# A decoder layer on eight cores: r quarters in pairs, their parts copied into place

## The chip, the cores and the metric

One Trainium2 chip, all eight cores. Each core works on its own 8 of the 64 sequences and holds all weights; nothing passes between cores. The time is device microseconds of the slowest core.

## The reference

One post-norm decoder layer on x of 64 x 128 x 256, in float32:

```python
x = layernorm(x + attn(x))          # 16 heads of 64, with a learned bias by distance
x = layernorm(x + xattn(x, ctx))    # 16 heads of 16, causal
x = layernorm(x + moe(x))           # 8 experts of 128, top 2
```

The change touches the first attention's learned bias. There

```python
R = (X @ Wr + br).reshape(b, t, h, nb)          # nb = 10 basis functions for each head
D = where(valid, b_nd[:, clip(d, 0, maxlen-1)], 0)   # d = t - p
extra = einsum('bhtn,ntp->bhtp', R, D)
logits = Q @ K / 8 + causal + extra
```

so for each token and head ten numbers weight ten functions of the distance.

## The kernel before, in words

A core's 8 sequences are 4 groups of two (N2 = 256 tokens). A group's first attention has 8 slots of two heads each for both sequences (half "A"), its cross attention 8 slots (half "B"); the halves run A0, A1, B0, A2, B1, A3, B2, B3, which makes 64 slots. Step t of the loop takes slot t + 1 through the mask (VectorE), the exponentials (ScalarE), the reciprocal (VectorE) and the normalising (GpSimd), and turns slot t on TensorE (L802), whose copy VectorE brings back to SBUF. Score products come for two slots at a time (SCORE, L787), and so do the weighted sums (WEIGH).

All other work is a list of items such as K/1@2 (item K, part 1, group 2), which the table STEPS (L52 to L144) puts into steps, in three parts: in odd steps VectorE and ScalarE take the first part ahead of the slot's mask and exponentials, in even steps behind them; the second part follows, then VectorE's prob copy and reciprocal (and TensorE's turn), then the third part. Every engine goes through the table in that order and takes its share of each item, and each engine's queue is in order, so a wait holds all that stands behind it. SP issues all transfers in the table's order: weight loads (TW, TC), inputs (TX, LDX), bias writes (BW) and bias reads (BR), stores (ST). The results of TensorE go through three banks in rotation (BANK, free_bank, L561).

Most products are made three times (helper `three`, L570 to L574): operands are split into a rounded high part and a low rest, and high x high, low x high and high x low are added in PSUM.

The r part. A quarter R/n@g is the r of four heads for a group: 40 numbers (RW) a token. Wr comes from the host with its columns written three times for each quarter, so a quarter's product has 120 rows (R3): six multiplies of 128*120 by 256 columns (L671). ScalarE adds br and evicts to r_f (L904). Under RS, VectorE builds the operand r_st in two instructions (L1056, L1058): rows 0 to 39 and 80 to 119 the rounded high part, rows 40 to 79 the low rest. Two bias products follow for each quarter (C, L683), which multiply r_st with the Toeplitz constant toep; VectorE subtracts them from the mask into c_s (L1067), SP writes c_s to DRAM (BW, L502) and reads it back askew (BR, L491), which gives the bias tile that the slot's mask adds. Of the 16 quarters the first two (R/0@0 and R/1@0) are made directly from unsplit operands (L590); all other quarters wait for the split of Wr (SPLIT/0) and of x (XS).

Of the kernel before, what the change touches and what calls it, by code (L numbers as in the profile page):

```python
# [111 lines left out]
    47: ("SCORE", "", ""),  # L112
    48: ("", "GX@1 VX@2 GA@1 GATE@1 WEIGH", ""),
    49: ("SCORE WP/0@3", "", "GT@1 WP/1@3"),
    50: ("", "WPN@3 WPT@3 FC/0@1", "WEIGH"),
    51: ("LN1@3 TX/7@0 FC/1@1 GB/0@1 SCORE", "GB/1@1", "X1T@3"),
    52: ("FC/2@1 X1L@3 WEIGH HG/0@1", "CS@3", "HG/1@1 GB/2@1"),
    53: ("SCORE QX@3", "HG/2@1 FC/3@1", ""),
    54: ("MO/0@1 WEIGH KX@3", "", ""),
    55: ("GB/3@1 HG/3@1 MO/1@1 SCORE", "", "MO/2@1"),  # L120
    56: ("MO/3@1 WEIGH", "MON@1", ""),
    57: ("MOT@1 WO@2 WON@2 SCORE WOT@2", "LN2@2 VX@3", "ST@1 X2T@2 X2L@2"),
    58: ("LN3@1 WEIGH", "", ""),
    59: ("SCORE", "RT@2", ""),
    60: ("GA@2", "FC/0@2 GX@2 GATE@2 FC/1@2 WEIGH", "FC/2@2 GT@2"),
    61: ("", "SCORE GB/0@2", ""),
    62: ("WO/0@3 HG/0@2 GB/1@2", "WEIGH", ""),
    63: ("", "WON/0@3 HG/1@2 WOT/0@3 FC/3@2 GB/2@2", "LN2/0@3"),
    64: ("MO/0@2", "GB/3@2 WEIGH HG/2@2 X2T/0@3", "MO/1@2 HG/3@2"),
    65: ("X2L/0@3", "WON/1@3", ""),  # L130
    66: ("WOT/1@3", "WO/1@3 RT/0@3 MO/2@2 MO/3@2", ""),
    67: (
        "GX/0@3 LN2/1@3 GX/1@3",
        "FC/0@3 X2T/1@3 FC/1@3 MON@2 GA/0@3 GATE/0@3",
        "X2L/1@3 GT/0@3 RT/1@3 FC/2@3 GB/0@3 FC/3@3",
    ),
    68: (
        "HG/0@3 GB/1@3 FC/4@3 GA/1@3",
        "MO/0@3 GATE/1@3 GB/2@3 GT/1@3 FC/5@3 ST@2 MOT@2 HG/1@3 FC/6@3 GB/3@3 HG/2@3 MO/1@3 GB/4@3 GB/5@3 "
        "HG/3@3 HG/4@3 FC/7@3 ST/0@3",  # L140
        "GB/6@3 HG/5@3 HG/6@3 MO/2@3 ST/1@3 LN3@2 GB/7@3 HG/7@3 MON/0@3 MOT/0@3 MO/3@3 MO/4@3 MON/1@3 "
        "MO/5@3 MOT/1@3 MO/6@3 MO/7@3 LN3/0@3 LN3/1@3",
# [31 lines left out]
def decoder_kernel(nc, x, x_t, ctx_t, wq, bq, wk, wv, wproj, bproj, wr, br, b_diag,  # L174
# [50 lines left out]
    with ExitStack() as es:  # L225
# [21 lines left out]
        bq_s = sb("bq_s", HD // P)
        br_s = sb("br_s", 4)
# [1180 lines left out]
```

## Time and profile before

| | us |
|---|---|
| median of 3 runs | 347.68 (345.5 to 347.77) |
| profiled execution, whole time | 345.83 |
| its span on the slowest core | 344.0 |
| spans of all cores | 340.0 to 344.0 |

The span runs from the first to the last instruction of the slowest core; 1.8 us lie around it. Rows name a line of the kernel, an engine and an operation with its tiles. PE is TensorE's multiply, PEld its weight load, DVE VectorE, ACT ScalarE, POOL GpSimd, SPq the queue of SyncE. Multiplies are pipelined: each shows 0.28 us, though a stream of them starts one every 0.12 us.

### The profile page before, as it was taken

How to read it: one execution, taken by the hardware profiler on the slowest of the kernel's cores; microseconds unless marked ns; L12 is line 12 of the kernel's file. 1: busy time of each engine (PE TensorE's matmuls, PEld its weight loads, DVE VectorE, ACT ScalarE, POOL GpSimd, SP SyncE). 2: the span in 40 equal slices, each digit the busy share in tenths (PEclk: the TensorE clock that was granted, in tenths of full speed). 3: DMA queues.
4: the chain of work that ended last, by engine and by line, in shares of the span. 5: the costliest groups of instructions: out<-in, count | busy, mean ns of one | idle time of the engine just before them, and what ended most of it. 6: DMA issues, size and time to landing. Idle time of an engine off the chain costs nothing.

```text
span 344.0 us, 8488 instructions; the slowest of 8 cores (340.0 to 344.0 us)
## 1 busy us (share of the span) xinstructions
PE 317.1 (92%) x2852; PEld 286.8 (83%) x2852; DVE 236.5 (69%) x978; ACT 203.0 (59%) x692; POOL 123.6 (36%) x137
## 2 busy tenths in 40 slices
PE   0599989998899999999999999999999998999993
PEld 0488879888788889899889999999788986888993
DVE  0566767746767587668765855686867678887675
ACT  2566677646585467567555877358548973791210
POOL 2025343211422434343222333533423833346222
PEclk9899999999999999999999999999999999999999
DMA  6857886854441022641110223042000000100001
GB/s 155 273 186 172 256 221 202 229 152 148 95 112 58 8 68 92 164 148 31 48 51 0 92 71 89 33 135 94 23 0 3 2 1 2 33 0 2 1 2 61
DMA packets 19031, 30.19 MB, mean 88 GB/s; under 512 B 2230, under 2 KB 8886, under 8 KB 18990
## 3 DMA queue, kind: packets, MB, share of 16 engines
q1 hardware_dynamic: 18990, 29.67, 30.4%
q8 instruction: 23, 0.38, 0.5%
q14 instruction: 18, 0.15, 0.2%
HBM read 19.96 MB, written 9.70 MB: 86 GB/s over the span
## 4 chain that ended last, share of the span: by engine, by line
PE 59%; DVE 10%; issue 9%; DMA 9%; POOL 6%; ACT 5%; SPq 1%; DVEq 0%; POOLq 0%; ACTq 0%
PE ps_f L572 8%; PE ps_f L573 7%; PE ps_f L574 7%; PE ps_t L802 7%; PE ps_mo L642 6%; PE ps_s L787 5%; PE ps_mo L628 5%; POOL prob L1358 5%; DMA k_t<-in_wq 3%; ACT prob L937 3%; PE ps_av L825 3%; PE ps_av L831 3%; DMA bias_scratch<-c_s 2%; PE ps_f L716 2%; DMA x<-in_wpj_t 2%
## 5 line engine op out<-in xcount | busy, mean ns | idle before, releaser
L937 ACT ACTIVATE prob<-prob,low 128x128 f32<-128x128 f32 x256 | 99.6, 391 | 62.2 <-DVE low L1250 61.8
L1358 POOL TENSOR_TENSOR prob<-prob,inv 128x512 f32<-128x512 f32 x64 | 67.9, 1061 | 142.6 <-DVE inv L1259 142.6
L1270 DVE COPY prob_t<-ps_t 128x512 f32<-128x512 f32 x64 | 44.0, 687 | 21.1 <-PE ps_t L802 19.2
L937 ACT ACTIVATION_READ_ACCUMULATOR prob<-prob,low 128x1 f32 x256 | 48.0, 188 | 0.0
L802 PE MATMUL ps_t<-const,prob 128*128 128x128 f32 x256 | 40.3, 280 | 5.9 <-POOL prob L1358 5.4
L802 PEld LDWEIGHTS ps_t<-const,prob 128*128 128x128 f32 x256 | 28.2, 140 | 12.5 <-POOL prob L1358 9.6
L1250 DVE CUSTOM_DVE_ANT_0 prob<-ps_s,const 128x128 f32<-128x128 f32 x128 | 29.5, 285 | 4.0 <-PE ps_s L787 3.7
L1250 DVE CUSTOM_DVE_ANT_0 prob<-ps_s,bias 128x128 f32<-128x128 f32 x128 | 29.3, 285 | 4.2 <-PE ps_s L787 3.7
L642 PE MATMUL ps_mo<-wp_s,at 128*128 128x256 f32 x128 | 29.3, 381 | 0.0
L1067 DVE TENSOR_TENSOR c_s<-const,ps_f 128x512 f32<-128x512 f32 x32 | 21.6, 678 | 8.7 <-DMA bias_scratch<-c_s 4.5
L642 PEld LDWEIGHTS ps_mo<-wp_s,at 128*128 128x128 f32 x128 | 23.7, 190 | 3.3
L572 PE MATMUL ps_f<-x_t_hi,wfc_s_hi 128*128 128x256 f32 (+1 forms) x80 | 23.2, 290 | 0.0
L573 PE MATMUL ps_f<-x_t_lo,wfc_s_hi 128*128 128x256 f32 (+1 forms) x80 | 22.3, 279 | 0.0
L574 PE MATMUL ps_f<-x_t_hi,wfc_s_lo 128*128 128x256 f32 (+1 forms) x80 | 22.3, 278 | 0.0
L1250 DVE DVE_READ_ACCUMULATOR2_ANT low<- 128x1 f32 x256 | 21.1, 83 | 0.0
L572 PE MATMUL ps_f<-wv_s_hi,xt_hi 128*128 128x256 f32 x64 | 19.0, 297 | 0.0
L787 PE MATMUL ps_s<-kx,qx 32*128 32x128 f32 x256 | 18.6, 283 | 0.3 <-DVE kx L1094 0.3
L787 PE MATMUL ps_s<-k_t,qkv 64*128 64x128 f32 x256 | 18.6, 285 | 0.0
L572 PE MATMUL ps_f<-xt_hi,wq_s_hi 128*128 128x256 f32 x60 | 17.9, 299 | 0.5 <-ACT qkv L881 0.5
L831 PE MATMUL ps_av<-prob_t,vx 128*32 128x128 f32 x256 | 17.1, 276 | 1.0 <-DVE prob_t L1270 1.0
L573 PE MATMUL ps_f<-wv_s_lo,xt_hi 128*128 128x256 f32 x64 | 18.0, 281 | 0.0
L787 PEld LDWEIGHTS ps_s<-kx,qx 32*128 32x128 f32 x256 | 15.5, 186 | 2.9 <-issue 1.5
(192 smaller groups left out, 893.0 us busy)
## 6 DMA issues: line engine op xcount, KB each, us to landing
bias_scratch<-c_s SPq DMA_DIRECT2D x32, 264.0 KB, 2.9
bias<-bias_scratch SPq DMA_DIRECT2D x32, 256.0 KB, 4.3
raw<-in_x_t SPq DMA_DIRECT2D x4, 256.0 KB, 4.3
at<-in_wv SPq DMA_DIRECT2D x2, 512.0 KB, 5.3
raw<-in_ctx_t SPq DMA_DIRECT2D x4, 256.0 KB, 4.7
xn<-in_x SPq DMA_DIRECT2D x4, 256.0 KB, 4.0
wp_s<-in_wproj SPq DMA_DIRECT2D x2, 512.0 KB, 6.9
x<-in_wfc_t SPq DMA_DIRECT2D x4, 256.0 KB, 4.5
```

Of the source, the lines that this page charges most:

```text
L572: nc.tensor.matmul(out_ap, stationary(0), moving(0), start=first, stop=False)
L573: nc.tensor.matmul(out_ap, stationary(0), moving(1), start=False, stop=False)
L574: return nc.tensor.matmul(out_ap, stationary(1), moving(0), start=False, stop=last)
L642: last = nc.tensor.matmul(MOB[:, n * E:(n + 1) * E], at[:, c * N2 + n * T:c * N2 + (n + 1) * T], wp_s[:, c * E:(c + 1) * E], start=c == 0, ...
L787: last = nc.tensor.matmul(S[(k + j) % 2][:, h * T:(h + 1) * T], lhs, rhs, start=True, stop=True)
L802: last = nc.tensor.transpose(TP[:, h * T:(h + 1) * T], prob[k % 2][:, h * T:(h + 1) * T], ident[:, :])
L831: last = nc.tensor.matmul(AV[32 * hb:32 * hb + 32, c * T:(c + 1) * T], vx[:, col:col + 32], rhs, start=h % 2 == 0, stop=h % 2 == 1)
L937: nc.scalar.activation(p[:, h * T:(h + 1) * T], p[:, h * T:(h + 1) * T], ACT.Exp, bias=low[k % 2][:, h:h + 1], scale=-1.0, accum_out=total ...
L1067: nc.vector.tensor_tensor(c_s[n % 2][:, 0:4 * T].rearrange("p (h t) -> p h t", h=4), cmask[:, :].unsqueeze(1).to_broadcast([P, 4, T]), F[: ...
L1250: nc.vector.tensor_tensor_reduce(prob[k % 2][:, h * T:(h + 1) * T], S[k % 2][:, h * T:(h + 1) * T], add, 1.0, 3.0e38, ALU.add, ALU.min, lo ...
L1270: nc.vector.tensor_copy(prob_t[k % 2][:, :], TP[:, :]).then_inc(prob_out[kind], 1)
L1358: nc.gpsimd.tensor_tensor(p, p, inv[k % 2][:, :].unsqueeze(2).to_broadcast([P, 4, T]), ALU.mult).then_inc(normed[kind], 1)
```

## The change

Two quarters are computed at a time. R/0@g and R/1@g are now pairs (in group 0 only R/2, since the first two quarters stay direct), each a product of 80 rows with Wr's columns once. ScalarE evicts the pair with br added and rounded to a high part, VectorE takes the rest from the same bank to a low part (`r_parts`, two buffers). RS of these quarters is no longer VectorE's: SP copies high, low and high rows (40 rows of 256 numbers each) by three transfers to the three places in r_st, and C waits for all three (`r_in`). A bank that held a pair is free when VectorE's low part is done. Wr is loaded in two pieces: the direct quarters' columns three times as before, and two more copies' worth for the split (TC/9); the direct items read it through `wr_raw`, the split through `source`. br gets two more columns, one for each kind of pair. SP's RS waits for the pair's low part and for the bias products that last used the buffer. The whole table STEPS is written anew; some of its lines, and the code:

```diff
@@ -51,95 +51,95 @@
...
-    -1: ("SPLIT/6@0 BR/2@0 XS@1 TC/4@0 BW/4@0 K/2@0 BR/3@0 SCORE", "Q/2@0 C/5@0 BW/5@0 TW/8@0", "TX/2@0 V/0@0"),
-    0: ("", "BR/4@0 RS/3@0 BR/5@0 Q/3@0", ""),
...
-    8: ("SPLIT/13@0 TW/16@0 V/1@1 RS/3@1", "R/3@1", "WEIGH SPLIT/14@0 SPLIT/15@0"),
-    9: ("", "SCORE K/2@1 BR/4@1 BR/5@1 WP/0@0 TX/3@0 SPLIT/16@0 TW/17@0", ""),
...
-    18: ("", "WPN@1 WP/1@1 WPT@1 R/2@2 WEIGH C/2@2 LN1@1", ""),
...
-    25: ("WO@0 WON@0 WOT@0 BR/4@2 BW/6@2", "SCORE BR/5@2 K/2@2 LN2@0", "LDX@2 Q/3@2 X2L@0 QX@1 X2T@0 C/7@2"),
-    26: ("XS@3 WEIGH", "BW/7@2 K/3@2", ""),
-    27: ("RT@0 BR/6@2 GX@0 SCORE BR/7@2", "V/1@2", "GA@0 R/0@3 Q/0@3"),
-    28: ("", "GATE@0", "WEIGH"),
-    29: ("", "SCORE V/2@2 BW/0@3 RS/0@3", "KX@1"),
...
-    34: ("WPN@2 WPT@2 FC/0@0 BR/0@3 LN1@2 FC/1@0", "GB/0@0 WEIGH X1L@2", "BW/3@3 X1T@2 FC/2@0 C/2@3"),
-    35: ("SCORE HG/0@0", "BW/4@3 BR/1@3 K/0@3", ""),
...
-    38: ("C/4@3", "FC/3@0 WEIGH V/0@3", ""),
...
+    -1: ("SPLIT/7@0 TC/6@0 BR/3@0 C/4@0 BR/4@0 BW/5@0 SCORE", "Q/2@0 XS@1 V/0@0", "K/2@0"),
...
+    8: ("C/4@1 SPLIT/13@0 TW/15@0 SPLIT/14@0", "RS/3@1 BR/2@1 XS@2 WEIGH C/5@1", ""),
+    9: ("Q/2@1 SCORE WP/0@0", "SPLIT/15@0 WP/1@0", "BR/3@1 BW/4@1 C/6@1 R/0@2"),
...
+    18: ("WPN@1 WP/1@1 BR/0@2", "WPT@1 RS/2@2 R/1@2 WEIGH", ""),
...
+    25: ("SCORE WO@0 Q/2@2 WON@0 Q/3@2 WOT@0 K/2@2", "RS/3@2 LN2@0", "QX@1 X2T@0"),
+    26: ("BW/5@2", "C/6@2 X2L@0 WEIGH", ""),
...
+    28: ("R/0@3 GA@0 K/3@2", "RS/0@3", "WEIGH"),
+    29: ("", "BR/6@2 SCORE Q/0@3 C/0@3", ""),
...
+    35: (
+        "WPT@2 FC/0@0 FC/1@0 C/3@3 LN1@2 FC/2@0 GB/0@0 RS/2@3 TX/6@0 R/1@3 FC/3@0 HG/0@0 BW/2@3 BW/3@3 "
+        "TX/7@0 X1L@2 BR/1@3 X1T@2 SCORE",
...
@@ -239,13 +239,13 @@
-        wr_s = pair("wr_s", KC * 4 * R3)
+        wr_s = pair("wr_s", KC * 4 * RW)
-        br_s = sb("br_s", 4)
+        br_s = sb("br_s", 6)
@@ -262,6 +262,7 @@
+        r_parts = [sb(f"r_parts{j}", 2 * N2, F32R) for j in range(2)]
@@ -365,6 +370,19 @@
+        def r_count(it):
+            return it[1] if it[2] == 0 else 2 * it[2] + 1 + it[1]
+        def r_pair_of(it):
+            return r_count(it) - 2
+        def wait_r_copied(eng, quarters):
+            eng.wait_ge(r_in[0], 48 * ((quarters - 1) // 2))
+            eng.wait_ge(r_in[1], 48 * ((quarters - 2) // 2))
@@ -409,7 +427,7 @@
-        split_w = whole(wr, wr_s, 4 * R3, 1.0)
+        split_w = [(wr, [t[:, :].rearrange("p (k h r) -> p k h r", k=KC, h=2) for t in wr_s], 1.0)]
@@ -435,6 +453,16 @@
+        def wr_raw():
+            return at[:, 0:KC * 8 * RW].rearrange("p (k n) -> p k n", k=KC)
+        def source(n):
+            if n:
+                return stage(n)
+            return at[:, 0:KC * 8 * RW].rearrange("p (k h r) -> p k h r", k=KC, h=2)[:, :, :, 2 * RW:4 * RW]
@@ -466,6 +494,10 @@
+                if n == 0:
+                    sp.dma_start(wr_raw()[:, :, 0:2 * R3], wr.rearrange("(k p) n -> p k n", p=P)[:, :, 0:2 * R3]).then_inc(ld_w[0], 16)
+                    return
@@ -503,7 +535,10 @@
-                    sp.dma_start(br_s[0:R3, :], br[:, :]).then_inc(ld_br, 16)
+                    sp.dma_start(br_s[0:R3, 0:4], br[:, :]).then_inc(ld_br, 16)
+                elif n == 9:
+                    sp.dma_start(wr_raw()[:, :, 2 * R3:8 * RW],
+                                 wr.rearrange("(k p) n -> p k n", p=P)[:, :, 2 * R3 + 2 * RW:2 * R3 + 4 * RW]).then_inc(ld_wr2, 16)
@@ -534,6 +569,15 @@
+                    elif what == "RS" and 4 * g + n >= 2:
+                        q = 4 * g + n
+                        sp.wait_ge(r_low, q // 2)
+                        need(sp, pe["C"], 2 * (q - 1))
+                        rows = slice((n % 2) * RW, (n % 2 + 1) * RW)
+                        for d, part in enumerate((0, 1, 0)):
+                            sp.dma_start(r_st[n % 2][d * RW:(d + 1) * RW, :].bitcast(F32),
+                                         r_pair[(q // 2 - 1) % 2][part][rows, :].bitcast(F32)).then_inc(r_in[n % 2], 16)
@@ -563,7 +607,13 @@
-                    te.wait_ge(ev[w], BANKED[w] * g + m + 1)
+                    if w == "R":
+                        if r_count(users[b]) < 2:
+                            te.wait_ge(ev["R"], m + 1)
+                        else:
+                            te.wait_ge(r_low, r_pair_of(users[b]) + 1)
+                    else:
+                        te.wait_ge(ev[w], BANKED[w] * g + m + 1)
@@ -587,7 +637,7 @@
-                        last = nc.tensor.matmul(F[0:R3, 0:N2], stage(0)[:, k, n * R3:(n + 1) * R3],
+                        last = nc.tensor.matmul(F[0:R3, 0:N2], wr_raw()[:, k, n * R3:(n + 1) * R3],
@@ -668,9 +718,10 @@
+                    h = 1 if g == 0 else n
-                        last = three(F[0:R3, 0:N2],
-                                     lambda a: wr_s[a][:, (k * 4 + n) * R3:(k * 4 + n + 1) * R3],
+                        last = three(F[0:2 * RW, 0:N2],
+                                     lambda a: wr_s[a][:, (k * 2 + h) * 2 * RW:(k * 2 + h + 1) * 2 * RW],
@@ -678,7 +729,10 @@
-                    te.wait_ge(ev_rs, 4 * g + hb + 1)
+                    if 4 * g + hb < 2:
+                        te.wait_ge(ev_rs, hb + 1)
+                    else:
+                        te.wait_ge(r_in[hb % 2], 48 * ((4 * g + hb) // 2))
@@ -855,7 +909,9 @@
-                nc.scalar.activation(high, stage(n), ACT.Copy, scale=f).then_inc(w_hi, 1)
+                if n == 0:
+                    act.wait_ge(ld_wr2, 16)
+                nc.scalar.activation(high, source(n), ACT.Copy, scale=f).then_inc(w_hi, 1)
@@ -897,8 +953,18 @@
-                    act.wait_ge(pe["R"], 4 * g + n + 1)
-                    need(act, ev_rs, 4 * g + n)
+                    act.wait_ge(pe["R"], r_count(it) + 1)
+                    if r_count(it) >= 2:
+                        j = r_pair_of(it)
+                        if j == 0:
+                            act.wait_ge(br_set, 2)
+                        elif j >= 2:
+                            wait_r_copied(act, 2 * j)
+                        c = 5 if g == 0 else 4 + n
+                        nc.scalar.activation(r_pair[j % 2][0], F[0:2 * RW, 0:N2], ACT.Identity,
+                                             bias=br_s[0:2 * RW, c:c + 1]).then_inc(ev["R"], 1)
+                        return
+                    need(act, ev_rs, n)
@@ -999,6 +1065,11 @@
+                dve.wait_ge(ld_br, 16)
+                by_pair = br_s[:, 0:4].rearrange("p (a b) -> p a b", b=2)
+                nc.vector.tensor_copy(br_s[0:2 * RW, 4:6], by_pair[0:2 * RW, :, 1]).then_inc(br_set, 1)
+                dve.wait_ge(br_set, 1)
+                nc.vector.tensor_copy(br_s[0:RW, 4:6], by_pair[0:RW, :, 0]).then_inc(br_set, 1)
@@ -1046,7 +1117,16 @@
-                elif what == "RS":
+                elif what == "R" and r_count(it) >= 2:
+                    dve.wait_ge(ev["R"], r_count(it) + 1)
+                    if g == 0:
+                        dve.wait_ge(br_set, 2)
+                    hi, lo = r_pair[r_pair_of(it) % 2]
+                    c = 5 if g == 0 else 4 + n
+                    nc.vector.scalar_tensor_tensor(out=lo, in0=F[0:2 * RW, 0:N2], scalar=br_s[0:2 * RW, c:c + 1], in1=hi.bitcast(F32),
+                                                   op0=ALU.add, op1=ALU.subtract).then_inc(r_low, 1)
+                elif what == "RS" and 4 * g + n < 2:
```

## Rows read from the trace of the kernel before

**Rows 1.** The page: busy us, share of the span and instructions of each engine.
```profile
PE 317.1 (92%) x2852; PEld 286.8 (83%) x2852; DVE 236.5 (69%) x978; ACT 203.0 (59%) x692; POOL 123.6 (36%) x137
```

**Rows 2.** Windows of the slowest core: busy us by engine, granted clock, DMA share, GB/s.
```profile
10.00:20.00 10.00, 6.50 (x22) 4.79 (x21) 5.39 (x12) 5.37 (x10) 0.00 (x0) 0.83 0.67 218
70.00:80.00 10.00, 10.00 (x81) 9.09 (x77) 4.33 (x15) 4.34 (x13) 1.40 (x1) 1.00 0.52 142
140.00:150.00 10.00, 10.00 (x86) 9.19 (x87) 5.09 (x20) 5.46 (x19) 3.17 (x5) 1.00 0.78 203
160.00:170.00 10.00, 9.89 (x106) 8.80 (x103) 7.85 (x35) 6.58 (x28) 3.12 (x3) 1.00 0.01 2
```

**Rows 3.** The page: the chain that ended last, share of the span by engine.
```profile
PE 59%; DVE 10%; issue 9%; DMA 9%; POOL 6%; ACT 5%; SPq 1%; DVEq 0%; POOLq 0%; ACTq 0%
```

**Rows 4.** Waits: who waited for whom; us in total, times, longest us.
```profile
PEld ps_t L802 <- POOL prob L1358: 9.6, 18, 1.5
...
PE ps_t L802 <- POOL prob L1358: 5.4, 9, 1.3
...
PE ps_f L683 <- DVE r_st L1058: 0.5, 1, 0.5
```

**Rows 5.** Timeline of TensorE at an r quarter: start us, us, instruction.
```profile
50.69 0.28 PE L574 MATMUL ps_f<-xt_hi,wk_s_lo 128*128 128x256 f32 x1
...
51.41 0.28 PE L574 MATMUL ps_f<-xt_hi,wr_s_lo 128*120 128x256 f32 x1
```

**Rows 6.** Groups by line and form, VectorE: busy us, mean ns.
```profile
L1058 DVE SCALAR_TENSOR_TENSOR r_st<-r_f,const,r_st 120x256 fp32r<-120x256 f32 x16 | 7.8, 490 | 0.6
L1056 DVE TENSOR_SCALAR r_st<-r_f,const 120x256 fp32r<-120x256 f32 x16 | 7.1, 445 | 2.9 <-ACT r_f L904 2.7
```

**Rows 7.** Groups by line and form, ScalarE: busy us, mean ns.
```profile
L937 ACT ACTIVATE prob<-prob,low 128x128 f32<-128x128 f32 x256 | 99.6, 391 | 62.2 <-DVE low L1250 61.8
...
L927 ACT ACT_TABLE_LOAD x7 | 9.0, 1283 | 4.0 <-PE ps_f L574 3.9
L937 ACT ACT_TABLE_LOAD x6 | 7.7, 1283 | 0.1
L904 ACT ACTIVATE r_f<-ps_f,br_s 120x256 f32<-120x256 f32 x16 | 7.5, 469 | 6.9 <-PE ps_f L574 3.2 <-DVE r_st L1058 2.0 <-DMA br_s<-in_br 1.6
```

**Rows 8.** Timeline of SP: start us, us on the queue, one issue.
```profile
23.39 0.32 SPq L491 DMA_DIRECT2D bias<-bias_scratch  x1
```

**Rows 9.** Waits of SP's queue: us in total, times, longest us.
```profile
SPq L353 <- DVE c_s L1067: 120.1, 27, 20.1
```

**Rows 10.** DMA issues: KB each, median us from issue to landing.
```profile
bias<-bias_scratch SPq DMA_DIRECT2D x32, 256.0 KB, 4.3
...
out<-xn SPq DMA_DIRECT2D x3, 256.0 KB, 2.2
...
at<-in_wr SPq DMA_DIRECT2D x1, 480.0 KB, 6.9
...
out<-y SPq DMA_DIRECT2D x2, 128.0 KB, 1.7
...
x<-in_wg_t SPq DMA_DIRECT2D x1, 8.0 KB, 5.4
```

**Rows 11.** Score products (L787): duration ns min/median/max, first and last start us.
```profile
L787 PE MATMUL ps_s<-k_t,qkv x256: 272/272/374, 28.5 to 235.5; 64*128 64x128 f32 x128
...
L787 PE MATMUL ps_s<-kx,qx x256: 270/270/372, 103.6 to 303.4; 32*128 32x128 f32 x128
```

**Rows 12.** The chain that ended last, in order of time: start us, us, what.
```profile
4.11 11.12 DMA k_t<-in_wq
...
25.15 5.17 DMA raw<-in_x_t
...
30.70 0.28 DVE prob L1250
...
35.57 1.09 PE ps_s L787 x16
```

More of the change, by code:

```diff
@@ L53 @@
     -7: (
-        "XS@0 TX/0@0 SPLIT/0@0 TW/0@0 TC/2@0 R/0@0 TC/0@0 TC/1@0 TW/1@0 TC/3@0 TW/2@0 CONST/0@0 TW/3@0 "
-        "TW/4@0 RS/0@0 SPLIT/1@0 RS/1@0",
-        "R/1@0 TW/5@0 TW/6@0 CONST/1@0 SPLIT/2@0",
-        "",
-    ),
[53 rows of a table removed]
[L112 to L136, printed above, removed]
-    68: (
[L138 to L142, printed above, removed]
+        "TC/0@0 TW/0@0 TC/9@0 SPLIT/0@0 TX/0@0 TC/1@0 TC/2@0 XS@0 TW/1@0 R/0@0 TW/2@0 TC/3@0",
@@ new lines @@
+        "RS/0@0 CONST/0@0 SPLIT/1@0 TW/3@0 R/1@0",
+        "TW/4@0 SPLIT/2@0 TW/5@0",
+    ),
[46 rows of a table added]
+    ),
+    36: ("MO/0@0 GB/1@0 GB/2@0", "WEIGH BW/4@3", ""),
+    37: ("CS@2 SCORE V/0@3 HG/1@0", "GB/3@0", ""),
+    38: ("Q/1@3 C/4@3 RS/3@3 HG/2@0 WEIGH", "BR/2@3 Q/2@3", "MO/1@0"),
+    39: ("", "C/5@3 SCORE", "BR/3@3 V/1@3 K/1@3"),
+    40: ("", "WEIGH MO/2@0 HG/3@0", "BR/4@3"),
+    41: ("SCORE C/6@3", "K/2@3", "WON@1"),
+    42: ("BW/5@3 WO@1 WEIGH WOT@1", "MO/3@0", "BW/6@3 MON@0"),
+    43: ("SCORE", "LN2@1 Q/3@3 BR/5@3", "C/7@3 BW/7@3"),
@@ new lines @@
+    44: ("MOT@0 X2L@1 BR/6@3", "K/3@3 WEIGH", ""),
+    45: ("X2T@1 BR/7@3", "V/2@3 SCORE LN3@0 QX@2", ""),
+    46: ("KX@2", "ST@0 V/3@3", "WEIGH"),
+    47: ("", "SCORE RT@1", ""),
+    48: ("CS@3 LDX@3 VX@2", "WEIGH", ""),
+    49: ("", "SCORE GX@1 WP/0@3 GA@1 GATE@1", ""),
+    50: ("WP/1@3 WEIGH WPN@3", "WPT@3 GT@1 LN1@3 FC/0@1", "FC/1@1 GB/0@1 HG/0@1"),
+    51: ("", "SCORE GB/1@1", "X1T@3"),
+    52: ("FC/2@1 WEIGH", "X1L@3", ""),
+    53: ("", "FC/3@1 SCORE", "KX@3 HG/1@1"),
+    54: ("WEIGH GB/2@1 HG/2@1 MO/0@1 QX@3", "", "MO/1@1"),
@@ new lines @@
+    55: ("GB/3@1 SCORE HG/3@1 MO/2@1", "", "MO/3@1"),
+    56: ("MON@1 WEIGH", "", "MOT@1 WON@2"),
+    57: ("WOT@2 WO@2", "SCORE VX@3 LN2@2 ST@1", "X2T@2"),
+    58: ("WEIGH X2L@2", "LN3@1", ""),
+    59: ("GX@2", "SCORE RT@2", ""),
+    60: ("FC/0@2 FC/1@2 GA@2 GATE@2", "", "WEIGH GT@2"),
+    61: ("", "SCORE GB/0@2", "HG/0@2 GB/1@2"),
+    62: ("", "WON/0@3 ST@2 WOT/0@3 WO/0@3 FC/2@2 WEIGH", ""),
+    63: ("LN2/0@3 FC/3@2 HG/1@2 ST/0@3", "GB/2@2 MO/0@2 ST/1@3", "X2T/0@3 GB/3@2 X2L/0@3"),
+    64: ("", "WEIGH HG/2@2 MO/1@2", "HG/3@2"),
@@ new lines @@
+    65: ("WON/1@3", "WOT/1@3", "RT/0@3 LN2/1@3 WO/1@3"),
+    66: ("MO/2@2", "", ""),
+    67: ("", "MO/3@2 GA/0@3 X2T/1@3 X2L/1@3 FC/0@3", "GATE/0@3 RT/1@3 GX/0@3 FC/1@3 GX/1@3 GT/0@3 GA/1@3"),
+    68: (
+        "FC/2@3 GB/0@3 HG/0@3 FC/3@3 GATE/1@3 MON@2 GB/1@3 HG/1@3 FC/4@3 FC/5@3 MOT@2 GT/1@3 GB/2@3 "
+        "MO/0@3 GB/3@3",
+        "MO/1@3 HG/2@3 GB/4@3 FC/6@3 HG/3@3 LN3@2 MO/2@3 GB/5@3 HG/4@3 GB/6@3 MO/3@3 HG/5@3 FC/7@3 MO/4@3 "
+        "HG/6@3 GB/7@3 MON/0@3 MO/5@3 MO/6@3",
+        "HG/7@3 MOT/0@3 MON/1@3 MOT/1@3 LN3/0@3 LN3/1@3 MO/7@3",
@@ L297, in decoder_kernel @@
         hg_hi, hg_lo = [hg[0], hg[1], x2_t[0]], [hg[2], x2_t[1]]
+        r_pair = [(t[0:2 * RW, 0:N2], t[0:2 * RW, N2:2 * N2]) for t in r_parts]
         S = [ps("ps_s0"), ps("ps_s1")]
@@ L321, in decoder_kernel @@
         c_split, c_split_lo = sem("c_split"), sem("c_split_lo")
-        r_rounded, ev_rs = sem("r_rounded"), sem("ev_rs")
+        br_set = sem("br_set")
+        r_rounded, ev_rs, r_low = sem("r_rounded"), sem("ev_rs"), sem("r_low")
+        r_in = [sem(f"r_in{j}") for j in range(2)]
         x1t_hi, x2t_hi = sem("x1t_hi"), sem("x2t_hi")
@@ L336, in decoder_kernel @@
         bias_r = [sem(f"bias_r{k}") for k in range(8)]
-        ld_const, ld_br, ld_bq, ld_toep = sem("ld_const"), sem("ld_br"), sem("ld_bq"), sem("ld_toep")
+        ld_const, ld_br, ld_wr2, ld_bq, ld_toep = sem("ld_const"), sem("ld_br"), sem("ld_wr2"), sem("ld_bq"), sem("ld_toep")
         ld_wp, ld_wo, ld_bproj, pad_set = sem("ld_wp"), sem("ld_wo"), sem("ld_bproj"), sem("pad_set")
@@ L989, in split_low @@
                 dve.wait_ge(w_hi, n + 1)
-                nc.vector.scalar_tensor_tensor(out=low_part, in0=stage(n), scalar=f, in1=high.bitcast(F32), op0=ALU.mult,
+                nc.vector.scalar_tensor_tensor(out=low_part, in0=source(n), scalar=f, in1=high.bitcast(F32), op0=ALU.mult,
                                                op1=ALU.subtract).then_inc(w_lo, 1)
```

74 rows, old and new, of the table STEPS are left out of this document.

## Prediction

> **What bounds the kernel now.** I read the page's busy line first: TensorE is busy 92% of the span, VectorE 69%, ScalarE 59%, GpSimd 36% [rows 1]. A share of busy time is a mean, so next the windows: in the last three TensorE is busy 10.00, 10.00 and 9.89 of 10 us at the full clock (granted 1.00, the 2.4 GHz level), while VectorE and ScalarE lie between 4 and 8 [rows 2]. Then the chain that ended last: 59% of it is TensorE, 10% VectorE, 9% DMA, 6% GpSimd, 5% ScalarE [rows 3]. Then the waits: after the first weights have come, TensorE's longest are the softmax turns, which wait for GpSimd's normalised tile: 5.4 us on the multiplies and 9.6 us in 18 places on the weight loads, out of 64 turns. The bias product waited only 0.5 us, once, for its r operand [rows 4]. So from about 18 us on TensorE's instruction stream is the bound, with some 18 steps of 64 in which the softmax chain ends later than the stream.
>
> **The part that is removed.** One r quarter is six multiplies with 256 columns. In the stream they start 0.12 us apart: from the last multiply of the K item to the sixth of the quarter it is 51.41 - 50.69 = 0.72 us [rows 5]. VectorE's rounding rows count 16 quarters [rows 6], two of them direct, so 14 go through these six multiplies; a shorter row count in PSUM (80 for 120) changes nothing, as 256 columns still pass. The change keeps the two direct quarters and makes 7 pairs out of the 14: 7 x 0.72 = 5.0 us less on TensorE. In steps that wait for the softmax chain anyway the shorter stream buys nothing: 18 of 64, so I take 5.0 x 46/64 = 3.6 us (ends: 5.0 and 0).
>
> VectorE loses 14 x (0.445 + 0.490) = 13.1 us of rounding and gains 7 x 0.49 = 3.4 us for the pair's low part, priced by the same kind of instruction [rows 6]: 9.7 us less. The low part now stands at R's place and waits there for ScalarE, which in even steps has four exponentials ahead of it; each such instruction takes 0.39 us [rows 7], so some 1 to 1.6 us a pair, 7 to 11 us of waiting in all, about what it gave up. I cost this at nothing; the 30% idle time of VectorE covers it, and without that cover each pair would push one mask back by 1 to 1.6 us. ScalarE loses 7 x 0.47 = 3.3 us of evictions. By the new table the four FC items of group 0 stand in one step, with no exponential between them, so I count 11 table loads where there are 13, 2 x 1.28 us [rows 7]; ScalarE is 5% of the chain, so nothing is taken, 2.6 us is the end.
>
> The Trainium skill ("ScalarE: Activation LUTs", What ACT_TABLE_LOAD costs) prices a switch at about 2.66 us, as a drain comes on top of the load. By that the two loads would be worth 5.3 us of ScalarE's time instead of 2.6; the rows show 1.28 us for the load alone, and the sum takes nothing for either.
>
> **The part that is added.** Fourteen quarters are no longer built in place: SP issues three copies of 40 rows (40 KB each), 42 in all, on its one in-order queue. An issue takes 0.32 us [rows 8], 13.4 us in all; SP waited 120 us for bias products alone [rows 9], so its own time is covered. What matters is (a) the landing and (b) what stands behind a waiting copy: the next bias write or read, the next weight load, and through them a mask.
>
> (a) No row shows a copy from SBUF to SBUF. The nearest are the stores of 128 and 256 KB, 1.7 and 2.2 us, and against them the bias reads, 4.3 us, and 8 KB of gate weights that needed 5.4 us in the load phase [rows 10]. So size is not what small transfers pay for, the queue ahead of them is. I take 2.2, and keep 1.7 and 5.4. From the pair's first multiply to the operand in place: 0.72 + 0.47 + 0.49 + 3 x 0.32 + 2.2 = 4.8 us, against some 2.1 us now. A step lasts (302.3 - 28.5) / 62 = 4.4 us: 32 score pairs, two steps each, the first begun at 28.5, the last 1.1 us before its last multiply at 303.4 [rows 11, 12]. In the new table most bias products stand two or more steps behind their copies. Three do not: R/0@3 in step 28 with C/0@3 in 29; RS/3@1 in step 8, which SP reaches only behind TW/15@0, with C/6@1 in 9; RS/3@2 in 25, behind BR/4@2, with C/6@2 in 26. Those steps lie near 73, 148 and 161 us, where the DMA engines are busy 0.52, 0.78 and 0.01 of the time [rows 2]. I give each 4.8 - 4.4 = 0.4 us on TensorE: +1.3 us.
>
> The Trainium skill ("DMA: Bandwidth & Descriptors", Rules for kernel authors) speaks against the form: many small transfers are to be joined into one, as under 64 KB one pays mostly overhead. Read strictly, three overheads would be paid where I put three issues and one landing; that is priced, from rows, among the rivals.
>
> (b) BR/2@1 stands behind RS/3@1 and BR/1@2 behind RS/2@2, which waits for R/1@2 of the same step. Two WP products of 16 multiplies each stand ahead of the turn that needs BR/2@1; I take nothing, and the slower rival carries the rest.
>
> **The head.** The first direct products wait for the load of wr, 480 KB, 6.9 us from issue to landing [rows 10], and the first Q waits for the second half of wq, 4.11 + 11.12 = 15.2 us, on the chain [rows 12]. In that stretch 218 GB/s came in [rows 2]. The change loads 320 of wr's 480 columns, 160 KB less: -0.7 us. The first mask began at 30.70, right behind the load of the second x block, whose 5.17 us lie on the chain, since VectorE splits that block first [rows 12]; its scores were ready at 29.7 (28.5 and the 1.1 us of a pair's products). In the new table the split stands behind the first mask: -1.0 us (ends 0 and -1.0). Two tiny copies of br's columns are nothing.
>
> **The sum.** -3.6 - 0.7 - 1.0 + 1.3 = -4.0 us. The profiled execution took 345.83 us, 1.8 us around its span of 344.0, so 341.8, which is 1.2% less. It lay 0.5% under the median of the runs, 347.68; the same share off the median gives **343.7 us**. About 1% is what a measurement of this kernel can tell from no change.
>
> **The rivals.**
> *More is gained.* All 5.0 us count, since the table around the waiting steps is written anew, and the two table loads come off the path too: -5.0 - 0.7 - 1.0 - 2.6 = -9.3, 336.5, by the median 338.3 us. For it: the busy windows of 10.00. Against: the 15 us of turns that wait for GpSimd.
> *Nothing is gained.* The order of all items is new, and the softmax chain (mask, exponentials, reciprocal, normalise, turn) sets the steps from which R was taken; the 3.6 us turn into longer waits of the turns, and the head's 1.7 are lost where the splits of wk end later than the loads. What is left is +1.3 or so: 347.1, by the median 349.0 at worst, 347.7 in the middle. For it: the 18 waiting steps. Against: 59% of the chain is TensorE.
> *Slower: the copies land late.* If a copy lands like a bias read (4.3 us), the chain is 6.9 us and each of the three places costs 2.5 us: 7.6 in place of 1.3, sum +2.3, by the median 350.0 us. At 5.4 us it is 10.9, sum +5.6, and 353.3; the middle is 351.6 us. It decides from the point where the landing is 2.2 + 4.0/3 = 3.5 us: there the gain is gone. For it: DMA shares of 0.52 and 0.78 in two of the places, and one queue. Against: the stores of 1.7 and 2.2 us. A harsher form: the three copies land one after another, 6.6 us where I have 3.2, so 3.4 us more at each place, sum +6.3, 352.1, by the median 354.0 us. Against it: SP goes on to the next issue after 0.32 us. By the skill's rule on small transfers, named above, it would go this way.
> That the work is not halved can't be: the pairs are counted in the table.
>
> **How the numbers follow.** Forecast 0.45 (its own range 340.5 to 346.5), more 0.17, nothing 0.17, slower 0.21, of which 0.04 is the harsher form. The forecast's centre lies just beyond the 1% mark of 344.2, so 0.31 of it counts as faster and 0.14 as same; "more" is faster throughout; of "nothing" 0.15 is same and 0.02 beyond 351.2; of "slower" 0.15 is beyond it and 0.06 short of it. Faster 0.48, same 0.35, slower 0.17. The range goes from a little under "more" to the slower rival near its upper landing: 337 to 352.
>
> **What would show it.** In the profile after: 14 + 14 + 14 multiplies of 128*80 where there were 84 of 128*120, TensorE's stream some 5 us shorter; copies into r_st landing near 2.2 us; a wait of the bias product for the r copies of under 2 us in total; the first Q near 14.6 us; 11 table loads; the first mask before 30 us. It is wrong if the bias product waits 5 us or more for the copies, if masks wait for the bias read, or if the waits of the turns for GpSimd grow from 15 us by as much as the stream shrank.

## The result and the profile after

The changed kernel is slower: 358.52 us median of four runs (358.01 to 359.46) against 346.59 us for the kernel before beside it. The ratio is 1.036, with a 95% interval of 1.0323 to 1.0397. The profiled execution took 358.01 us, with a span of 356.2 us on the slowest core. The prediction had said 343.7 us and a range of 337 to 352; its slowest rival ended at 354.0. In what follows, ratios are always against the kernel before in the same session (its medians were 344.8 to 346.6 us), so 1% is 3.5 us; they leave out the few executions in which a lower granted clock on one die made the run longer, so that a ratio can differ a little from that of the medians shown.

The page, in the columns of [rows 1] and [rows 3]: busy us of each engine, and the chain that ended last.

```profile
PE 317.1 (89%) x2810; PEld 286.4 (80%) x2810; DVE 226.5 (64%) x959; ACT 196.3 (55%) x683; POOL 123.9 (35%) x137
...
PE 59%; DVE 9%; issue 8%; DMA 7%; ACT 6%; SPq 6%; POOL 4%; DVEq 0%; POOLq 0%; ACTq 0%
```

The work did shrink: 42 multiplies fewer (2810 for 2852), VectorE 10.0 us less, ScalarE 6.7 us less. But TensorE's share fell from 92% to 89%, and SP's queue, 1% of the chain before, is now 6% of it: some 21 us. The windows of the slowest core show the holes (that at 80 us stands in two of the eight cores; the others have TensorE busy for 9.8 us or more there); before, these five had TensorE busy for 9.86, 9.00, 8.47, 10.00 and 10.00 us (their like stand in [rows 2]). Columns: PE, PEld, DVE, ACT and POOL busy us (instructions), granted clock, DMA share, GB/s.

```profile
20.00:30.00 10.00, 5.45 (x32) 4.50 (x34) 5.63 (x6) 4.63 (x8) 5.14 (x2) 0.90 0.63 181
30.00:40.00 10.00, 9.90 (x76) 9.35 (x74) 2.64 (x19) 5.58 (x21) 3.58 (x4) 0.75 0.68 213
80.00:90.00 10.00, 7.56 (x49) 6.87 (x48) 3.97 (x20) 2.99 (x13) 1.04 (x1) 0.98 0.82 254
130.00:140.00 10.00, 6.26 (x57) 5.53 (x56) 4.26 (x22) 5.29 (x21) 3.35 (x3) 0.87 0.32 101
170.00:180.00 10.00, 7.21 (x80) 6.38 (x76) 5.66 (x27) 4.83 (x20) 2.08 (x2) 1.00 0.32 104
```

What are the copies themselves? One line's instructions (ns min/median/max):

```profile
L579 SPq DMA_DIRECT2D r_st<-r_parts x42: 706/722/849, 18.2 to 222.4; - x42
```

An issue takes 0.72 us and not the 0.32 us of a bias read [rows 8], so a trio holds SP for 2.3 us and all 42 for 30 us. The chain in order of time (start us, us, what) at two of the holes, its short pieces and the mask's left out:

```profile
170.06 0.49 DVE r_parts L1127
...
170.56 0.76 SPq L579
...
171.37 0.72 SPq L579
...
172.14 0.71 SPq L579
...
172.97 2.80 DMA bias<-bias_scratch
...
176.27 0.66 ACT prob L1003 x3
```

Here no product waits for a copy; a bias read stands behind one. SP's queue in these microseconds:

```profile
167.19 0.32 SPq L534 DMA_DIRECT2D bias_scratch<-c_s  x1
170.56 2.29 SPq L579 DMA_DIRECT2D r_st<-r_parts  x3
172.97 0.95 SPq L523 DMA_DIRECT2D bias<-bias_scratch  x2
```

The copies are RS/0@3 of step 28. SP stood still for 3.0 us, until VectorE had written the pair's low part at 170.55 us, then issued the three copies, and only then the bias read that was due, BR/6@2 of step 29; it lands at 175.77 us, the mask runs, the exponentials follow. The other hole:

```profile
131.95 1.28 POOL ct_lo L1402
133.78 0.76 SPq L579
134.59 0.72 SPq L579
135.36 2.04 DMA r_st<-r_parts
137.54 0.77 PE ps_f L737 x2
```

Here TensorE does wait for copies, but the landing is 2.04 us, counted from the start of the last issue, near the 2.2 us of the forecast. They were issued late: ahead of them in SP's order stands TX/5@0 (step 16), the load of a block whose buffer GpSimd must first have split (CS@1, step 20). The waits (us in total, times, longest), first of SP's queue, then of the mask on VectorE, then of TensorE:

```profile
SPq L358 <- DVE c_s L1147: 68.5, 18, 12.5
SPq L579 <- DVE r_parts L1127: 29.3, 3, 25.1
SPq L514 <- POOL ct_lo L1402: 24.7, 2, 20.1
```

```profile
DVE prob L1330 <- DMA bias<-bias_scratch: 4.2, 1, 4.2
```

```profile
PEld ps_t L856 <- POOL prob L1438: 8.9, 15, 2.3
...
PE ps_t L856 <- POOL prob L1438: 5.1, 6, 2.0
...
PE ps_f L737 <- DMA r_st<-r_parts: 3.9, 2, 3.2
```

The turns wait no longer for GpSimd than before: 14.0 us against 15.0 [rows 4]. The bias product waits 3.9 us for copies. The mask's wait is that for BR/6@2; it stands in the traces of all eight cores (3.9 to 5.2 us), and in the trace before no mask waits for a bias read. So most of the loss doesn't show as a wait of TensorE for the new thing; it lies behind SP's queue.

### The profile page after: what moved, and what is told of

Same layout as the page of the kernel before. It is cut to its first block, busy times and chain, and to the rows that moved or that the text cites. A ratio compares the mean times of both kernels' runs of the same rounds, so it can differ in the third digit from the quotient of the medians.

```text
span 356.2 us, 8407 instructions; the slowest of 8 cores (348.3 to 356.2 us)
## 1 busy us (share of the span) xinstructions
PE 317.1 (89%) x2810; PEld 286.4 (80%) x2810; DVE 226.5 (64%) x959; ACT 196.3 (55%) x683; POOL 123.9 (35%) x137
## 4 chain that ended last, share of the span: by engine, by line
PE 59%; DVE 9%; issue 8%; DMA 7%; ACT 6%; SPq 6%; POOL 4%; DVEq 0%; POOLq 0%; ACTq 0%
PE ps_f L622 8%; PE ps_f L623 8%; PE ps_f L624 8%; PE ps_t L856 7%; PE ps_s L841 6%; PE ps_mo L692 6%; ACT prob L1003 4%; PE ps_mo L678 3%; SPq L579 3%; PE ps_av L885 3%; POOL prob L1438 3%; PE ps_av L879 3%; DMA k_t<-in_wq 3%; DVE prob_t L1350 2%; PE ps_f L770 2%
## 5 line engine op out<-in xcount | busy, mean ns | idle before, releaser
L737 PE MATMUL ps_f<-toep,r_st 120*128 120x256 f32 x64 | 15.4, 326 | 9.8 <-DMA r_st<-r_parts 3.9
L937 ACT ACTIVATE qkv<-ps_f,bq_s 128x256 f32<-128x256 f32 x32 | 13.2, 464 | 13.3 <-PE ps_f L624 7.6
L622 PE MATMUL ps_f<-xt_hi,wk_s_hi 128*128 128x256 f32 x60 | 17.7, 294 | 3.1 <-DVE c_s L1147 3.1
L622 PE MATMUL ps_f<-xt_hi,wq_s_hi 128*128 128x256 f32 x60 | 18.9, 316 | 1.3 <-issue 0.9
L737 PEld LDWEIGHTS ps_f<-toep,r_st 120*128 120x128 f32 x64 | 10.1, 197 | 12.2 <-issue 5.6
L841 PE MATMUL ps_s<-k_t,qkv 64*128 64x128 f32 x256 | 19.5, 294 | 0.0
```

What stands on the lines that cost most here:

```text
L622: nc.tensor.matmul(out_ap, stationary(0), moving(0), start=first, stop=False)
L737: last = nc.tensor.matmul(F[:, s * N2:(s + 1) * N2], r_st[hb % 2][0:R3, s * T:(s + 1) * T], toep[0:R3, p * N2:(p + 1) * N2], start=True, s ...
L841: last = nc.tensor.matmul(S[(k + j) % 2][:, h * T:(h + 1) * T], lhs, rhs, start=True, stop=True)
```

## The experiments

Two theories. **A**: the copies' time on SP's single queue delays what stands behind them (bias writes and reads, loads), and what a copy waits for delays it too. **B**: the landing, TensorE waits until the copies are in place. Diffs are against the changed kernel. All ratios at a glance:

| what | us | ratio (95%) |
|---|---|---|
| the change | 358.52 | 1.0360 (1.0323 to 1.0397) |
| TX/5@0 moved | 353.32 | 1.0253 (1.0209 to 1.0297) |
| product twice | 359.53 | 1.0426 (1.0351 to 1.0501) |
| copies of 32 rows | 356.28 | 1.0282 (1.0236 to 1.0328) |
| no copies | 340.72 | 0.9862 (0.9827 to 0.9897) |
| copies issued, not awaited | 353.15 | 1.0200 (1.0138 to 1.0261) |
| four items moved, copies on SP | 354.04 | 1.0254 (1.0177 to 1.0331) |
| the same, copies on GpSimd | 346.55 | 1.0035 (1.0001 to 1.0068) |
| the same, copies on ScalarE | 354.32 | 1.0230 (1.0150 to 1.0311) |
| no copies, product twice | 344.17 | 0.9961 (0.9940 to 0.9981) |
| first six copies on GpSimd | 354.82 | 1.0288 (1.0246 to 1.0331) |
| copies doubled | 375.50 | 1.0841 (1.0792 to 1.0890) |
| table unmoved, copies on GpSimd | 348.15 | 1.0091 (1.0063 to 1.0119) |
| not awaited, read from DRAM | 349.38 | 1.0137 (1.0078 to 1.0195) |
| GpSimd, five more items moved | 347.72 | 1.0090 (1.0056 to 1.0125) |

**The copies, taken out.** C reads the pair's 80 high rows in place; the copies and the low rows of the bias are left out.

```diff
-  sp.dma_start(r_st[...][d * RW:(d + 1) * RW, :], r_pair[...][part][rows, :])   # 42 in all
-  te.wait_ge(r_in[hb % 2], 48 * ((4 * g + hb) // 2))
+  te.wait_ge(r_low, (4 * g + hb) // 2)      # and r_parts[...][0:2 * RW] in place of r_st
```

> Edit: the r copies are left out; the bias products of these quarters read the pair's high rows (80 of them) in place and wait for the pair's low part alone; all else, the table and TX/5 too, is as changed. Theory A: copies' issue and landing go, and with them most of the loss: 346 to 351 us; the stall at slots 21 to 23 goes too, as C/2@2 no longer stands behind TX/5. Theory B: 355 us or more. If copies are free the prediction's -4 us would stand: 343.

It is 1.4% faster than the kernel before, so the copies cost 5.0%, 17 us, and everything else in the change together gains 4.8 us (with the low rows of the bias left out).

**Issued, but not awaited.** As above, but the 42 copies stand where they stood in SP's queue.

```diff
-  te.wait_ge(r_in[hb % 2], 48 * ((4 * g + hb) // 2))
+  te.wait_ge(r_low, (4 * g + hb) // 2)      # the copies stay
```

> The 42 copies are issued as in the changed kernel and at the same places of SP's queue, but the bias product reads the pair's 80 high rows in place, so nothing on the path waits for a copy to land (the low rows are left out of the bias). Theory A (the copies' time on SP's one queue: 0.72 us an issue, and what stands behind the waiting copies): the loss stays, 352 to 359 us. Theory B (the landing: the bias product, and all behind it on TensorE, waits for the copies): it is gone, as in the kernel without copies, 341 to 344 us. Between the two the shares of A and B are read off.

The ratio is 1.0200: of the 5.0% that copies cost, 3.4% come back although nothing on TensorE waits for one. That is theory A. The other 1.6% appear when the bias product waits for them too. How they come about:

**TX/5@0 moved** behind the split that it waits for.

```diff
-    16: (..., "C/1@2 BW/0@2 TX/5@0 SPLIT/18@0 RS/1@2"),
+    16: (..., "C/1@2 BW/0@2 SPLIT/18@0 RS/1@2"),
-    20: ("", "BW/2@2 CS@1", ...),
+    20: ("", "TX/5@0 BW/2@2 CS@1", ...),
```

> Edit: the load of the fourth x block (TX/5@0) moves in the table from step 16 to step 20, right ahead of BW/2@2, so that SP no longer waits for GpSimd's split CS@1 with the r copies behind it. Theory A (SP's in-order queue makes the loss: 42 issues of 0.72 us and what waits in it): the stall at slots 21 to 23 goes, 4 to 6 us less, 353 us. Theory B (the new order of the items on the engines makes the loss, SP only shows it): within 1.5 us of 358.5. Theory C (the pair products are not worth 5 us on TensorE): no difference here.

353.32 us, 1.1% less, and the bias product's wait for copies falls from 3.9 to 0.7 us. So most of what looked like landing was copies held on SP behind another item's wait.

**Copies doubled**: each trio is issued once more, into a tile that nothing reads.

```diff
+  for d, part in enumerate((0, 1, 0)):
+      sp.dma_start(r_spare[d * RW:(d + 1) * RW, :], r_pair[...][part][rows, :])
```

> Each trio of copies is issued twice on SP, the second time into a tile that nothing reads, so 84 issues, 30 us more of SP's time; TensorE waits for the first trio alone. Theory A (SP's issue time ahead of the bias transfers): as much again as the issues cost in the changed kernel, 364 to 372 us. Theory B (landing): 358 to 361 us.

375.5 us, beyond the upper end of what was expected: +4.8%, about 17 us, for 42 more issues of 0.706 us (30 us). In this run some 0.56 us of each microsecond that SP spends on such issues shows in the run time. The head of its trace shows it best, with 3.63 us of TensorE in 10:

```profile
20.00:30.00 10.00, 3.63 (x20) 2.91 (x20) 3.53 (x3) 3.76 (x6) 4.48 (x2) 0.86 0.63 164
```

**Another queue, nothing else**: the copies are issued by GpSimd at the same places of the table.

```diff
-  sp.dma_start(r_st[...], ...)
+  nc.gpsimd.dma_start(r_st[...], ...)       # and the two waits on GpSimd
```

> The changed kernel and its table unmoved, all 42 copies issued by GpSimd: one thing is changed. TX/5@0 still waits on SP for GpSimd's split, but no copy stands behind it, only bias transfers. Theory A: 346 to 352 us. If moving the four items was what made GpSimd's queue good: 353 us or more.

348.15 us: 2.7% of the 5.0% are gone by this alone. It takes both off SP: the issues, and the waits that stand in front of them. The next three move four items of the table (TX/5@0, TX/7@0, RS/2@2, RS/2@3), once for each issuing queue.

```diff
-    18: (..., "WPT@1 RS/2@2 R/1@2 WEIGH", ""),
+    18: (..., "WPT@1 R/1@2 WEIGH", ""),
+    20: ("RS/2@2", "TX/5@0 BW/2@2 CS@1", ...),
-    35: "... GB/0@0 RS/2@3 TX/6@0 R/1@3 ... BW/3@3 TX/7@0 X1L@2 ..."
+    35: "... GB/0@0 TX/6@0 R/1@3 ... BW/3@3 X1L@2 ..."
+    36: ("RS/2@3 MO/0@0 ...", ...),
+    39: (..., "TX/7@0 BR/3@3 ..."),
```

> Only the table is changed, by moving four items: both loads of a raw block that waited for GpSimd's split of the block before it (TX/5@0, TX/7@0) go behind that split, and RS/2@2 and RS/2@3 behind the quarter whose low part they copy. The copies stay on SP. Theory A with the holding as its main part: 345 to 350 us, and SP's waits for ct_lo are gone. Theory A with the issue time as its main part (2.3 us in front of each bias transfer behind a trio): 351 to 353 us, no better than moving TX/5@0 alone (353.3). Theory B: no change from moving TX/5@0 alone.

> As the run before (the four items moved), and the 42 copies are issued by GpSimd on a queue of its own. GpSimd is busy 35% of the span. Theory A: the bias transfers no longer stand behind copies; 342 to 347 us, if an issue on GpSimd takes no more than 1 us and the normalising isn't pushed back by it; each trio lies on GpSimd for 2 to 3 us, which some turns will show. Theory B: as the run before within 1 us.

> As the run on SP with the four items moved, but the 42 copies are issued by ScalarE on a queue of its own. ScalarE is busy 55% and does the exponentials that each step waits for, so 2.2 us of issues ahead of them cost more than on GpSimd. Theory A: 343 to 350 us. Theory B: as the run on SP within 1 us.

On SP the four moves bring no more than TX/5@0 alone (1.0254 and 1.0253). The expectation takes that for the issue time as the main part, but RS/0@3, which holds back BR/6@2, was not among the four, and the mask still waits 4.0 us there. The longest wait of SP for a low part, the 25.1 us in front of RS/2@3, is gone with the moves (7.1 us at most), and no time was won by it. On GpSimd they give 346.55 us, which is the kernel before within 0.7%. On ScalarE 354.32 us: the copies leave SP, but the bias products now wait 7.6 us for them in 4 places (2.4 us on GpSimd). What they cost by standing between ScalarE's own instructions is not shown apart. The lines of the copies, on SP, GpSimd and ScalarE:

```profile
L579 SPq DMA_DIRECT2D r_st<-r_parts x42: 706/722/831, 17.6 to 215.3; - x42
```
```profile
L1398 POOL DMA_DIRECT2D r_st<-r_parts x42: 512/514/742, 21.6 to 206.7; - x42
```
```profile
L919 ACTq DMA_DIRECT2D r_st<-r_parts x42: 718/728/1176, 17.4 to 216.9; - x42
```

Where the time is lost, by the starts of GpSimd's 64 normalising instructions (us):

```
slot   before   after    four moved, SP   four moved, GpSimd   no copies
  1     36.46    41.59       40.74              35.97             36.62
  9     73.69    77.61       77.45              71.19             72.70
 20    125.63   130.55      127.86             122.75            122.86
 23    134.21   145.61      138.57             133.55            133.54
 29    161.65   171.85      164.86             161.02            159.83
 33    175.03   187.61      180.51             173.47            172.35
 34    181.39   196.51      189.41             182.37            181.25
 63    308.96   322.04      315.03             307.93            306.88
```

In the slots shown the kernel with the copies on GpSimd stays within some 1.5 us of the one without copies. With the copies on SP the first stretch is longer: at slot 9 these two kernels are 4.8 to 4.9 us behind the one without copies (and 3.7 us where the copies are not awaited). Between slots 20 and 23 the changed kernel takes 15.06 us where the three variants take 10.7 to 10.8: these 4.3 us are copies held behind TX/5@0.

Slots 29 to 33 hold BR/6@2 behind RS/0@3. On the eight cores they take 15.6 to 18.8 us in the changed kernel and 15.5 to 18.8 with the four items moved, but 12.4 to 12.6 with the copies on GpSimd or left out: some 3 us or more. They are as long where nothing waits for the copies (17.60 us on the slowest core). No run moves RS/0@3 behind BR/6@2 with the copies on SP, so how these microseconds split into SP's 3.0 us of waiting and 2.3 us of issues is not shown.

**Only the first six copies on GpSimd** (RS/2@0 and RS/3@0), to test the head.

```diff
-  elif what == "RS" and 4 * g + n >= 2:     # SP
+  elif what == "RS" and 4 * g + n >= 4:     # SP; 2 and 3 on GpSimd
```

> The changed kernel and its table, but the six copies of the first two copied quarters (RS/2@0, RS/3@0) are issued by GpSimd; the other 36 stay on SP. In the changed kernel these six stand on SP from 18.2 to 20.6 and 24.8 to 27.0 us, ahead of a weight load, the first bias reads and the second bias write, and 5 us are lost by slot 1. Theory A: these are gained back: 352.5 to 355 us. If the 5 us come from the new order of the loads and splits at the head: 357 to 359 us.

354.82 us, where theory A had it: six issues out of 42 account for 0.7%, with intervals that overlap a little.

**Rows and source of a copy.** Eight of each copy's 40 rows are left out:

```diff
-  sp.dma_start(r_st[n % 2][d * RW:(d + 1) * RW, :], ...)
+  sp.dma_start(r_st[n % 2][d * RW:d * RW + 32, :], ...)
```

> Edit: each r copy moves 32 rows instead of 40; 8 rows of each part are left out. If the number of rows (32 divides evenly over 16 DMA engines, 40 doesn't) makes the issue dear, an issue falls from 0.72 us to about 0.35 and the time by 2 to 5 us under theory A, by under 1 us under theory B. If copies from SBUF to SBUF are dear as such, the issue stays at 0.72 us and the time within 1 us of 358.5.

The issue falls from 0.72 to 0.57 us, and the run by 0.8%, with intervals that overlap a little. Then, not awaited, and reading 40 rows of Wr from DRAM in place of the pair (the copies and the low rows of the bias are left out):

```diff
-  sp.dma_start(r_st[n % 2][d * RW:(d + 1) * RW, :], r_pair[...][part][rows, :])
+  sp.dma_start((r_spare, r_f)[n % 2][d * RW:(d + 1) * RW, :], wr[part * RW:(part + 1) * RW, 0:N2])
```

> As the run whose copies nothing waits for (353.2 us), but each of the 42 transfers reads 40 rows of 256 numbers of Wr from DRAM and writes a tile that nothing reads; they wait for the same low part, stand at the same places of SP's queue and have the same count and size (the copies themselves and the low rows of the bias are left out). If the 0.72 us of an issue belong to a source in SBUF: an issue takes 0.32 to 0.45 us, and by the 0.4 us of run time for each us of issue that doubling the copies showed (17 us for 30) 42 x 0.35 x 0.56 = 8 us come back: 344 to 348 us. If they belong to 40 small rows or to small transfers: issues of 0.7 us, 352 to 355 us.

```profile
L582 SPq DMA_DIRECT2D r_spare<-in_wr x21: 290/415/433, 17.7 to 197.4; - x21
```

The same count, places and size, but 0.415 us an issue (the other 21 have the same median): most of the excess over 0.32 us belongs to the source in SBUF. The ratio, 1.0137 against 1.0200, goes the expected way, but by 2.2 us where 8 us were expected, and the two intervals overlap, so the gain is not settled. What is settled: with issues of 0.42 us, near the 0.32 us of the prediction, and with nothing waiting for a landing, the kernel is still 2.8%, some 9.5 us, slower than without the transfers. On the eight cores slots 29 to 33 still take 14.6 to 17.6 us. So most of the loss is there at nearly the prediction's price too.

**TensorE's share**: each pair's product is made twice, with and without copies (without them the low rows of the bias are left out again).

```diff
-                    for k in range(KC):
+                    for k in [k for _ in range(2) for k in range(KC)]:
```

> Edit: every pair product is made twice into the same bank, 42 more multiplies, which puts back the 5.0 us of TensorE's stream that the change saved. If TensorE's stream is what ends here, as the prediction had it: about +5 us, 363.5. If the engine now mostly waits for SP's copies and for masks at the places of R: under +2 us, 358.5 to 360.5.

> As the kernel without copies (340.7 us; the low rows of the bias left out), with the 42 multiplies that the change saved put back by making each pair's product twice. By the prediction's term the shorter stream of TensorE is worth 3.6 us of the 5.0 that the 42 multiplies take: 343.5 to 346 us. If instead the softmax chain sets the steps from which they were taken: no more than 342 us. With the copies, in the changed kernel, the same 42 multiplies cost 1 to 2 us.

Without copies the 42 multiplies are worth 1.0%, 3.4 us. With the copies the interval (1.0351 to 1.0501) reaches from nothing to 1.4%, so that run tells little.

**A faster version?** On GpSimd's queue, with five more moves, so that no bias product stands close behind its copies (RS/3@2 in step 24, RS/0@3 in 29, C/0@3 and C/1@3 in 30 and 31, RS/2@3 behind the normalising of 36; the expectation counts these five as six).

```diff
-    24: (..., "C/5@2"),
+    24: (..., "RS/3@2 C/5@2"),
-    25: (..., "RS/3@2 LN2@0", ...),
+    25: (..., "LN2@0", ...),
-    28: ("R/0@3 GA@0 K/3@2", "RS/0@3", "WEIGH"),
-    29: ("", "BR/6@2 SCORE Q/0@3 C/0@3", ""),
-    30: ("KX@1 C/1@3", "WEIGH", ""),
+    28: ("R/0@3 GA@0 K/3@2", "", "WEIGH"),
+    29: ("RS/0@3", "BR/6@2 SCORE Q/0@3", ""),
+    30: ("KX@1 C/0@3", "WEIGH", ""),
+    31: ("SCORE C/1@3", ...),
```

> All copies issued by GpSimd with the four items moved (346.6 us), and six more items moved so that no bias product stands close behind its copies and no copy behind the low part of the same step: RS/3@2 a step earlier, RS/0@3 a step later and C/0@3 and C/1@3 a step later, RS/2@3 behind the normalising of step 36. In the run before it TensorE's bias products waited 2.4 us for copies in 3 places and the chain went through three trios. If the landing is what is left against the kernel without copies (340.7): 342 to 345 us, a little under the kernel before. If what is left is GpSimd's own time (42 issues of 0.51 us, 22 us ahead of normalising): 346 to 348 us.

347.72 us: no gain. By its time it speaks for GpSimd's own 22 us of issues; but the bias product still waited 3.0 us for copies, in 3 places, so the moves did not take the landing away, and the two are not told apart. What the 1.7 to 2.3% between GpSimd's queue and no copies are made of stays open, and no version here that makes the whole bias beats the kernel before.

## Why the prediction was wrong

**What held.** The three gains: with copies out of the way the change wins 4.8 us where the prediction had 3.6 + 0.7 + 1.0 = 5.3. TensorE's term by itself, 3.6 of 5.0 us, measured 3.4 (the two intervals leave 1.5 to 5.3); the head's 1.7 were not measured apart. The counts came out (42 multiplies of 128*80 for 84 of 128*120; 11 table loads, x6 and x5). VectorE's low part waited 8.8 us for ScalarE, forecast 7 to 11, but that is luck: it is 4 waits, one of 5.4 us, and not 1 to 1.6 us at each of 7 pairs. The first Q began at 13.7 us, forecast 14.6, and the landing was 2.04 us in the one place on the chain, forecast 2.2. The first mask came at 31.2 us, which missed "before 30"; without copies it came at 28.0.

**The step that failed** is "its own time is covered": the prediction put the time of the copies on SP's queue at nothing, and the runs put it at 3.4%, some 12 us, with no product waiting for a copy. The cover was a sum: SP waited 120 us for bias products [rows 9], but a queue that runs in order is only covered if it is idle at that moment. The copies come due beside the bias transfers of the same slots; the bias write's wait for its product shrank from 120.1 to 68.5 us, and the run still grew. The 0.32 us under it was wrong too. It was taken from a transfer of another kind: a bias read goes from DRAM to SBUF, a copy from SBUF to SBUF, and its issue takes 0.72 us, so 30 us in place of 13.4. That is the smaller fault, as 2.8 of these 3.4% were lost with issues of 0.42 us as well. How much of the 17 us is issue time stays open: a microsecond of issue was worth 0.56 us of run time when the copies were doubled, some 0.4 with 32 rows and 0.2 with the source in DRAM, the last two not clear of the noise.

**The second step**, (b), "I take nothing" for what stands behind a waiting copy, named BR/2@1 and BR/1@2 as the places. The loss came at a third, BR/6@2 behind RS/0@3: 3 us or more in slots 29 to 33. (In the slot of BR/2@1 the mask of the slowest core waits 6.9 us, but 5.6 us without copies too.) And (b) missed the opposite case: the copies themselves stood behind TX/5@0, which waits for GpSimd, 20.1 us in one piece. That was 1.1% of the 5.0%, and it could be read in the table: step 16 against CS@1 in step 20. Of the prediction's signs of being wrong one came: a mask waited for its bias read.

**The rivals.** "The copies land late" had the sign and a middle of 351.6 us, but not the mechanism: the bias product waited 3.9 us for copies in all, most of it behind TX/5@0; of the three tight places RS/0@3 did cost, but through the bias read behind it; and the first large loss came at the head, where no place had been named. Its harsher form fell too: three copies in a row are in place 2.04 us after the last issue began, not one after another. "Nothing is gained" fell with the turns' 14.0 us.

The Trainium skill ("DMA: Bandwidth & Descriptors", Issuing engines are not separate DMA queues) says that issuing from several engines saves only the time in which a sequencer starts transfers, and that this is usually small against the transfer. The first half agrees with the runs: on GpSimd's queue the median landing was 1.9 to 2.5 us, against 2.04 us on SP, and what was saved lay on SP's queue. The second half is not so for these copies: 3 x 0.72 = 2.2 us of issue stand against 2.04 us of landing, and moving them, with the waits in front of them, was worth 2.7% of the run.

By the Trainium skill ("DMA: Bandwidth & Descriptors", Rules for kernel authors), under 64 KB one pays mostly overhead. The runs agree for 40 KB: the landing of 2.04 us is no shorter than that of a 128 KB store, 1.7 us [rows 10]. Most of what it cost in run time here was paid on the issuing queue.

## What to carry to other kernels

Price a transfer's issue by a row of the same kind of source and destination, and count it as time of an in-order queue: list what stands behind each issue, and what the issuing item waits for, before calling it covered. An idle sum of a queue says nothing about the moment at which its work comes due. If small copies must be made, look first at which queue has nothing urgent behind them; putting them there was worth more (2.7%) than moving the one load that held them on the old queue (1.1%); an order with every bias read ahead of a waiting copy was not run.

## What the runs showed of the hardware

An issue of 40 rows of 1 KB from SBUF to SBUF took 0.72 us on SP and 0.73 us on ScalarE, 0.51 us on GpSimd; 32 rows took 0.57 us on SP, and 40 rows out of DRAM 0.42 us, while a bias read of 256 KB takes 0.34 us there. In the changed kernel TensorE was busy for 2.47 of the 5 us from 25 us on, behind late transfers, and in the next 5 us, all busy, the granted clock was 0.51: the 1.2 GHz level for nearly all of them. Such a dip is not the copies' own. With the copies on GpSimd it came at 20 to 25 us (0.51, table unmoved, after 3.39 of 5 us busy) or not at all between 20 and 40 us (1.00, four items moved), and the kernel before shows 0.66 at 15 to 20 us.
